# The expert part of a mixture kernel, scheduled in twos with plain expert numbers

**Profile.** How to read it: one execution, slowest core, us unless ns; L and a number is a source line. 1 busy time by engine, 2 the same in 40 slices (tenths; PEclk the granted TensorE clock), 3 DMA queues, 4 the chain that set the end, 5 groups by cost and what they waited for, 6 DMA issues and landing times.

```text
span 125.0 us, 4093 instructions
## 1 busy us (share of the span) xinstructions
PE 114.0 (91%) x1411; PEld 90.1 (72%) x1411; DVE 81.6 (65%) x216; ACT 83.4 (67%) x218; POOL 69.5 (56%) x112
## 2 busy tenths in 40 slices
PE   6998999999999999999897999899999999999631
PEld 6897778989897998889786976465766576666310
DVE  1069999976335658888999362254677566756871
ACT  4057425676864286489997595989987989799310
POOL 2059999523100389291983000768987788778360
PEclk9999999999999999999999999999999999999995
DMA  2999200000000000000314555225211211121122
GB/s 53 279 357 277 76 0 0 5 0 8 5 0 8 0 5 0 5 0 0 60 29 83 100 98 98 45 46 104 66 50 42 84 42 46 44 76 55 42 84 84
DMA packets 9841, 7.68 MB, mean 61 GB/s; under 512 B 992, under 2 KB 9568, under 8 KB 9824
## 3 DMA queue, kind: packets, MB, share of 16 engines
q1 hardware_dynamic: 9824, 7.44, 22.6%
HBM read 3.24 MB, written 2.10 MB: 43 GB/s over the span
## 4 chain that ended last, share of the span: by engine, by line
PE 71%; DVE 12%; ACT 5%; POOL 3%; issue 2%; DMA 2%; POOLq 1%; SPq 0%; DVEq 0%
PE ps L579 12%; PE ps L530 12%; PE ps L443 11%; PE ps L368 7%; PE ps L599 4%; PE ps L406 4%; PE ps L385 4%; PE ps L489 4%; PE ps L377 3%; PE ps L589 3%; POOL rstd L755 3%; PE ps L452 3%; DMA xs<-in_x 2%; DVE var L818 2%; DVE tm L823 2%
## 5 line engine op out<-in xcount | busy, mean ns | idle before, releaser
L721 ACT ACTIVATE h_s<-ps,b_sel,back_sel 128x256 f32<-128x256 f32 x64 | 31.0, 565 | 5.4 <-PE ps L530 5.3
L755 POOL TENSOR_TENSOR rstd<-var,minus_half 128x8 f32<-128x8 f32 x16 | 27.2, 1717 | 12.8 <-DVE var L818 12.8
L793 POOL TENSOR_TENSOR w_s<-w_all,w_sel 128x64 f32 (+1 forms) x64 | 17.8, 303 | 13.2 <-DVE onehot_w L1043 11.7
L802 POOL TENSOR_TENSOR zr_s<-zv_s,minus_half 128x4 f32<-128x4 f32 x16 | 16.1, 1008 | 8.0 <-DVE zv_s L1061 8.0
L368 PE MATMUL ps<-consts,xs 128*128 128x128 f32 x128 | 17.9, 292 | 0.7 <-DVE xs L924 0.5
L530 PE MATMUL ps<-tl_split,w_split 128*128 128x256 f16 x128 | 18.1, 275 | 0.2 <-issue 0.2
L579 PE MATMUL ps<-h_s,w_s 128*64 128x256 f32 x128 | 17.3, 392 | 1.0 <-POOL w_s L793 0.6
L368 PEld LDWEIGHTS ps<-consts,xs 128*128 128x128 f32 x128 | 16.2, 202 | 2.2 <-issue 0.9
L443 PE MATMUL ps<-V,T 64*64 64x65 f32 (+1 forms) x448 | 17.1, 221 | 0.1
L1054 DVE SCALAR_TENSOR_TENSOR z_s<-ps,b_mix,tl_cm 128x256 f32<-128x256 f32 x16 | 7.7, 484 | 13.7 <-PE ps L579 13.7
L623 ACT ACTIVATE sq<-ps 128x512 f32<-128x512 f32 x16 | 9.6, 598 | 9.9 <-PE ps L368 9.8
(11 more groups left out here) (131 smaller groups left out, 186.5 us busy)
## 6 DMA issues: line engine op xcount, KB each, us to landing
xs<-in_x SPq DMA_DIRECT2D x8, 256.0 KB, 4.9
tl_split<-tl_half SPq DMA_DIRECT2D x32, 64.0 KB, 2.1
out_y<-xs SPq DMA_DIRECT2D x16, 128.0 KB, 1.7
w_all<-in_w SPq DMA_DIRECT2D x3, 256.0 KB, 6.5
smalls<-in_smalls SPq DMA_DIRECT2D x1, 178.0 KB, 5.6
consts<-in_consts SPq DMA_DIRECT2D x1, 105.5 KB, 4.3
consts<-in_consts SPq DMA_DIRECT2D x1, 64.0 KB, 1.9
```

What stands on the lines that cost most here:

```text
L721: a = nc.scalar.activation(h_s[:, r, b, k, :], ps_h[r][:, at:at + TOK], ACT.Gelu, scale=of_pair(back_sel, 2 * i + b)[:, k:k + 1], bias=of_ ...
L755: nc.gpsimd.tensor_tensor(rstd[:, n, j, :], var[:, n, j, :], minus_half[:, 0:4 * HP], ALU.pow)\
L793: a = nc.gpsimd.tensor_tensor(w2_s[:, r, b, k, :], w2_all[:, bass.ds(e, 1), :].rearrange("f e c -> f (e c)"), of_pair(w_sel, 2 * i + b)[:, ...
L802: nc.gpsimd.tensor_tensor(zr_s[:, r, :], zv_s[:, r, :], minus_half[:, 0:4], ALU.pow).then_inc(s_zr, 1)
```

**Old kernel.**

| what | value |
|---|---|
| time, median of 3 runs | 127.41 us (127.04 to 127.82) |
| profiled execution: its own time | 126.81 us |
| profiled execution: span | 125.0 us |
| PE busy | 114.0 us (91%) |
| PEld busy | 90.1 us (72%) |
| ACT busy | 83.4 us (67%) |
| DVE busy | 81.6 us (65%) |
| POOL busy | 69.5 us (56%) |
| granted TensorE clock, mean | 0.989 of full speed |
| first products (L530) | 75.4 to 114.0 us of the span |

**Task.**

```python
# x: (32, 64, 16, 16). CR = 8, E = 8 experts, K = 2 of them for each image, F = 128.
def reference(x, ...):
    x = x + _L0_conv_ref(_ln_c(x), w1, b1, w2, b2)   # channel norm, covariance square root, gate
    t = _to_tokens(x)                                # (32, 256, 64)
    t = t + _L0_ffn_ref(_ln_t(t), Wr, br, W1, b1, W2, b2, gamma, beta)
    return _from_tokens(t, x)

def _L0_ffn_ref(x, Wr, br, W1, b1, W2, b2, gamma, beta):
    logits = jnp.mean(x, axis=1) @ Wr + br           # one routing decision for each image
    routing_weights = jax.nn.softmax(logits, axis=-1)
    expected_loads = routing_weights.sum(axis=0) * (N / B)
    scale = jnp.where(expected_loads > capacity, capacity / expected_loads, 1.0)
    routing_weights = jax.nn.softmax(routing_weights * scale, axis=-1)
    top_w, top_i = jax.lax.top_k(rw_tok, K)
    top_w = jax.nn.softmax(top_w, axis=-1)
    h = jax.nn.gelu(jnp.einsum('nd,edf->enf', xf, W1) + b1[:, None, :], approximate=False)
    y = jnp.einsum('enf,efd->end', h, W2) + b2[:, None, :]
    w_dense = jnp.zeros((N, E)).at[jnp.arange(N)[:, None], top_i].add(top_w)
    out = jnp.einsum('ne,end->nd', w_dense, y).reshape(B, S, D)
    return _layer_norm(out + x, gamma, beta)
```

**Modification.** The expert numbers are no longer packed: the 64 numbers stand in one row, held within 0 and 7 by the step that writes them, and one load reads the eight of two pairs into eight registers. TensorE's order goes by two pairs: two first products, two second ones, and four turns, with a first and a last stretch of their own. The second product and the turn back have two PSUM slots each, hidden values and scaled W2 four slots. ScalarE waits for the first products of one image instead of a pair. The register loops of ScalarE, VectorE and GpSimd are written out. In the routing the copy of the numbers to float, the packing step and its product are gone, and GpSimd reads its first numbers before the routing weights are known.

```diff
--- before.py
+++ after.py
+SLOTS = 4
 NS_STEPS = 3
 EPS_LN_C, EPS_LN_T = 1e-6, 1e-5
...
         w_sel = sb("w_sel", [128, BATCH, TOPK])
-        e_pack = sb("e_pack", [1, PAIRS], i32)
+        e_num = sb("e_num", [1, BATCH * TOPK], i32)
         warm = sb("warm", [1, 1])
 
-        w2_s = sb("w2_s", [128, 2, 2, TOPK, C])
-        h_s = sb("h_s", [128, 2, 2, TOPK, TOK])
+        w2_s = sb("w2_s", [128, SLOTS, 2, TOPK, C])
+        h_s = sb("h_s", [128, SLOTS, 2, TOPK, TOK])
         z_s = sb("z_s", [128, 2, TOK])
         zq_s = sb("zq_s", [128, 2, 4, C + 1])
...
@@ -191,8 +189,8 @@
         ps_b2 = bank(6)[:, 64:64 + PAIRS]
 
         ps_h = [ps[:, r * 1024:(r + 1) * 1024] for r in range(2)]
-        ps_y = bank(4)[:, 0:TOK]
-        ps_zc = bank(5)[:, 0:TOK]
+        ps_y = [bank(4 + r)[:, 0:TOK] for r in range(2)]
+        ps_zc = [bank(4 + r)[:, TOK:2 * TOK] for r in range(2)]
         ps_zt = [bank(6 + r)[:, 0:TOK] for r in range(2)]
 
 
...
@@ -255,7 +253,7 @@
         s_split = [sem(f"tokens_split{j}") for j in range(2 * GROUPS)]
 
         s_w2s = sem("w2_scaled")
-        s_h = sem("h_done")
+        s_h = sem("h_of_image_done")
         s_gelu = sem("gelu_done")
         s_y = sem("y_done")
         s_z = sem("z_done")
@@ -291,37 +289,18 @@
 
             return place(n, j).rearrange("t (a c) -> t a c", c=C)
 
-        def expert_numbers(engine, i):
-
-            packed = engine.value_load(of_pair(e_pack, i), min_val=0, max_val=E ** (2 * TOPK) - 1)
-            numbers = [engine.snap(packed // E ** n % E, min_val=0, max_val=E - 1) for n in range(2 * TOPK)]
-            return lambda b, k: numbers[b * TOPK + k]
-
-        def of_pair(a, i):
-
-            if isinstance(i, int):
-                return a[:, i:i + 1] if len(a.shape) == 2 else a[:, i, :]
-            return a[:, bass.ds(i, 1)] if len(a.shape) == 2 else a[:, bass.ds(i, 1), :].rearrange("q p t -> q (p t)")
-
-        def follows(i, n):
-
-            return not isinstance(i, int) or i >= n
-
-        def run(step, i, r):
-
-            if not isinstance(i, int) or 0 <= i < PAIRS:
-                step(i, r)
-
-        def over_pairs(engine, turn):
-
-            last = PAIRS - 2
-            for i in range(DEPTH):
-                turn(i, i % 2)
-            with engine.Fori(DEPTH, last, 2) as i:
-                for r in range(2):
-                    turn(i + r, r)
-            for i in range(last, PAIRS + DEPTH):
-                turn(i, i % 2)
+        def expert_numbers(engine_type, w):
+
+
+            at = w * 4 * TOPK
+            _, numbers = nc.values_load_multi_w_load_instructions(
+                e_num[:, at:at + 4 * TOPK], engines=[engine_type], min_val=0, max_val=E - 1,
+                skip_runtime_bounds_check_because="the step that writes them holds them within 0 and E - 1")
+            return numbers
+
+        def number_of(numbers, i, b, k):
+
+            return numbers[(i % 2) * 2 * TOPK + b * TOPK + k]
 
         def per_c(ap):
 
@@ -516,21 +495,21 @@
                 step(*at)
 
 
-            def hidden(i, r, numbers):
-
-
-                if follows(i, 2):
+            def hidden(i, numbers):
+
+                if i >= 2:
                     pe.wait_ge(s_gelu, i - 1)
-                pe.wait_ge(s_split[i // HP], 64)
+                if i % HP == 0:
+                    pe.wait_ge(s_split[i // HP], 64)
                 for b in range(2):
                     for k in range(TOPK):
                         at = (b * TOPK + k) * TOK
-                        e = numbers(b, k)
+                        e = number_of(numbers, i, b, k)
                         for part in range(2):
-                            mm = nc.tensor.matmul(ps_h[r][:, at:at + TOK],
+                            mm = nc.tensor.matmul(ps_h[i % 2][:, at:at + TOK],
                                                   w1_split[:, bass.ds(e, 1), part, :].rearrange("c e f -> c (e f)"),
                                                   tl_split[:, i, b, :], start=(part == 0), stop=(part == 1))
-                mm.then_inc(s_h, 1)
+                    mm.then_inc(s_h, 1)
 
 
             pe.wait_ge(s_rv, routed("sums_apart"))
@@ -540,26 +519,23 @@
             pe.wait_ge(s_rv, routed("softmax"))
             nc.tensor.matmul(ps_load, load_ones[:, :], r_w[:, :], start=True, stop=True).then_inc(s_rp, 1)
             keep_busy(8)
-            pe.wait_ge(s_rv, routed("image_pack"))
-            nc.tensor.matmul(ps_pack, i_pack[:, :], const("pair_pack", BATCH), start=True, stop=True).then_inc(s_rp, 1)
             pe.wait_ge(s_rv, routed("spread_numbers"))
             nc.tensor.matmul(ps_num, ones_f[0:BATCH, 0:E], spread[:, 0, :, :].rearrange("r b k -> r (b k)"),
                              start=True, stop=True).then_inc(s_rp, 1)
-            pe.wait_ge(s_rv, routed("pack"))
+            pe.wait_ge(s_rv, routed("numbers"))
             keep_busy(3)
-            numbers = expert_numbers(pe, 0)
+            numbers = expert_numbers(ON_PE, 0)
             pe.wait_ge(s_rv, routed("onehot"))
             nc.tensor.matmul(ps_b1, small("ffn_b1", E), onehot_t[:, :, :].rearrange("e b k -> e (b k)"),
                              start=True, stop=True)
             nc.tensor.matmul(ps_back, w1_back[:, :], onehot_t[:, :, :].rearrange("e b k -> e (b k)"),
                              start=True, stop=True).then_inc(s_rp, 1)
             pe.wait_ge(s_w1, 3)
-            hidden(0, 0, numbers)
+            hidden(0, numbers)
             pe.wait_ge(s_rv, routed("spread_weights"))
             nc.tensor.matmul(ps_wsel, ones_f[0:BATCH, :], spread[:, 1, :, :].rearrange("r b k -> r (b k)"),
                              start=True, stop=True).then_inc(s_rp, 1)
-            numbers = expert_numbers(pe, 1)
-            hidden(1, 1, numbers)
+            hidden(1, numbers)
             pe.wait_ge(s_rv, routed("onehot_weights"))
             for b in range(2):
                 for k in range(TOPK):
@@ -568,48 +544,71 @@
             mm.then_inc(s_rp, 1)
 
 
-            def mix(i, r):
+            def mix(i):
 
                 pe.wait_ge(s_gelu, i + 1)
                 pe.wait_ge(s_w2s, i + 1)
-                if follows(i, 1):
-                    pe.wait_ge(s_z, i)
+                if i >= 2:
+                    pe.wait_ge(s_z, i - 1)
+                if i >= 4:
+                    pe.wait_ge(s_o, i - 3)
                 for k in range(TOPK):
                     for b in range(2):
-                        mm = nc.tensor.matmul(ps_y[b * C:(b + 1) * C, :], w2_s[:, r, b, k, :], h_s[:, r, b, k, :],
-                                              start=(k == 0), stop=(k == TOPK - 1))
+                        mm = nc.tensor.matmul(ps_y[i % 2][b * C:(b + 1) * C, :], w2_s[:, i % SLOTS, b, k, :],
+                                              h_s[:, i % SLOTS, b, k, :], start=(k == 0), stop=(k == TOPK - 1))
                 mm.then_inc(s_y, 1)
 
-            def turn_z(i, r):
+            def turn_z(i):
 
                 pe.wait_ge(s_z, i + 1)
-                if follows(i, 2):
+                if i >= 2:
                     pe.wait_ge(s_zn, i - 1)
                 for h in range(2):
-                    mm = nc.tensor.transpose(ps_zt[r][:, h * HALF:(h + 1) * HALF], z_s[:, r, h * HALF:(h + 1) * HALF],
+                    at = slice(h * HALF, (h + 1) * HALF)
+                    mm = nc.tensor.transpose(ps_zt[i % 2][:, at], z_s[:, i % 2, at], const("ident"))
+                mm.then_inc(s_zt, 1)
+
+            def turn_out(i):
+
+                pe.wait_ge(s_zn, i + 1)
+                if i >= 2:
+                    pe.wait_ge(s_o, i - 1)
+                if i + 2 < PAIRS:
+                    pe.wait_ge(s_z, i + 3)
+                for h in range(2):
+                    mm = nc.tensor.transpose(ps_zc[i % 2][:, h * HALF:(h + 1) * HALF], zn_s[:, i % 2, h, :],
                                              const("ident"))
-                mm.then_inc(s_zt, 1)
-
-            def turn_out(i, r):
-
-                pe.wait_ge(s_zn, i + 1)
-                if follows(i, 1):
-                    pe.wait_ge(s_o, i)
-                for h in range(2):
-                    mm = nc.tensor.transpose(ps_zc[:, h * HALF:(h + 1) * HALF], zn_s[:, r, h, :], const("ident"))
                 mm.then_inc(s_zc, 1)
 
             pe.wait_ge(s_rv, routed("b2_mix"))
-
-            for i in range(1, PAIRS + DEPTH):
-                r = i % 2
-                if 2 <= i < PAIRS:
-                    hidden(i, r, numbers)
-                run(mix, i - 1, 1 - r)
-                if i + 1 < PAIRS:
-                    numbers = expert_numbers(pe, i + 1)
-                run(turn_out, i - 4, r)
-                run(turn_z, i - 2, r)
+            numbers = expert_numbers(ON_PE, 1)
+            for n in range(2):
+                hidden(2 + n, numbers)
+                mix(n)
+            numbers = expert_numbers(ON_PE, 2)
+            turn_z(0)
+            turn_z(1)
+            for a in range(4, PAIRS - 2, 2):
```

(208 more changed lines are left out.)

**Outcome.** New time over old: 1.038, so slower.

The changed kernel takes 132.2 us (median of 4 runs, 132.0 to 132.43) against 127.25 us before (median of 4 runs, one more than stood behind the 127.41 above): a ratio of 1.038 (95% interval 1.034 to 1.042). It is 3.8% slower. The forecast was 125.2 us, faster than before, so it missed the direction.

A forecast was written before the change was run, and what follows sets the result against it. TensorE was taken to set the middle's pace (2.48 us a turn), ScalarE close behind at 2.33. Gains of 0.6 (middle), 0.8 (start) and 1.0 (end) made 2.4 us, 2.2 kept: 125.2 us, between 123.6 and 127.2.

The forecast's parts named there:

- Divisions fall away and a load serves two pairs: Middle of the expert part: about 2.45 us a pair instead of 2.50, 0.6 us gained over about twelve pairs.
- 0.15 us between 0.37 for the turn back and 0.22 for the turn to tokens: Middle, TensorE: equal work in both turns, the 0.15 us between them standing right behind reading and dividing of expert numbers.
- the wait behind the second of two second products: Middle: the last two transposes of two turns wait for that sum, so no more gain; no size given.
- GpSimd's numbers come early, Gelu starts sooner: Start: number handling leaves the path, Gelu starts after one image; 0.8 us gained.
- the first turn order helps: Start: the first turn order puts first products where Gelu starts; part of the 0.8 us gained.
- The last sum is turned at once: End: the new order turns the last sum at once; 1.0 us gained, perhaps less where VectorE's steps pile up.
- The distance of 1.47 us between the last sum and its square: End: 1.47 us for a turn of 0.22, since two other pairs' work stood between.
- The strongest way to the other side: Middle: dear load of eight and two-pair chain, TensorE waiting 0.6 us in seven double turns; 129.0 us; slower: 0.07.

**Why the prediction was wrong.**

The main cause: the order in twos costs 6.2 us, and the rest of the change, which gains 1.4 us, can't pay for it. With everything else of the change kept and only the order of one pair a turn put back on all engines, the kernel took 125.54 us (0.989 of the kernel before); with the order in twos it takes 132.2 (1.038). With the numbers changed alone, in the old kernel, it took 124.99 us (0.985), a gain of 2.0 us; the intervals of these two gains overlap. The largest piece of the 6.2 us, as the traces show it, is that the order in twos puts TensorE's turn to tokens close behind the second product whose sum it needs: TensorE waits for that sum, 2.73 us in the last stretch and about 0.3 in each middle double turn. In the old order the first and second products of other pairs stand between the two, and no turn to tokens waits for its sum. Slower first products in the middle and a longer idle at the start make up the rest.

Where the 6.2 us lie, by stage. Three traces are compared, from the first expert product to the last output step: that of the changed kernel, that of its copy in the order of one pair, and that of the copy with double turns in the middle alone. From the second to the first this stretch grew by 5.9 us (45.7 to 51.6).

- **Middle (pairs 6 to 13), 1.3 us.** Four double turns took 5.2 to 5.3 us each (21.1 together), two single ones 4.95 (19.8 for eight). Double turns put back in the middle alone, with all else in the order of one pair, cost 1.4 us (1.000 against 0.989). In the double turn from 95.43 us the four turns took 1.20 us where twice two take 1.00, since they hold a wait of about 0.3 us for the sum behind the second of two second products. Its sixteen first products took 2.23 us to the start of the second ones (2.09 to 2.23 in the four double turns), where twice eight took 1.94. Its second products took 0.14 us less than two single ones (1.88 against 2.02). Together this is the 0.35 us a double turn.
- **Start, 1.6 us.** From the first expert product to the first products of pair 6, with the same work done by then, the changed kernel took 14.25 us, the copy with single turns there 12.68. The largest piece is an idle TensorE of 1.15 us before the first products of pair 2, where the copy has 0.32 before its first second product.
- **End, 3.0 us.** From the end of the last middle turn, with the same work left, the changed order took 16.22 us to the last output step (111.33 to 127.55), the copy with single turns there 13.23. TensorE idled three times before a turn to tokens until VectorE's sum came, 1.55 + 0.59 + 0.59 = 2.73 us, and once, 1.01 us, until a normalisation had read the PSUM place that the last turn to tokens writes. All idle times of this stretch add up to 6.1 us in the changed order and 3.4 with single turns, which are not free of waits for normalisations either. That this stretch carries a part is also shown by a run: with another order of it the changed kernel took 130.4 us instead of 132.2.

The spans of the two traces differ by 7.7 us, 1.8 more than that. The expert part began 0.9 us later in the changed kernel's trace (75.97 against 75.07), but in eight traces that start lay between 74.85 and 75.97 without a link to the order, and the wait for the last store to land was 2.3 us, against 1.4. What sets these two is open; they are in single traces, and the medians differ by less, 6.2 us by the ratios. The kernel with double turns in the middle alone, which differs from the changed one only in start and end, is 4.8 us faster by the ratios; the traces have 1.6 + 3.0 = 4.6 for the two.

Point by point:

1. *Divisions fall away and a load serves two pairs: a pair falls from 2.50 to 2.45 us, 0.6 gained over twelve pairs.* Right in size for the numbers: in the old order a pair fell from 2.53 us (ten turns before) to 2.47 with the new numbers. It was read from the wrong row, though: 0.15 us between 0.37 for the turn back and 0.22 for the turn to tokens was put down to the divisions, but without any divisions the chain of waits still has 0.37 and 0.22; the time came out of the first products, 0.97 us to the start of the second ones instead of 0.97 to 1.09. The term failed for the order in twos, which was given the same 2.45 and takes 2.65 (5.31 for two pairs). The forecast named the wait behind the second of two second products as a reason why no more could be gained, and gave it no price in the sum; it is about 0.3 us in each double turn.
2. *GpSimd's numbers come early, Gelu starts sooner: 0.8 us gained at the start.* Right in size for this part, and partly by luck: with the numbers changed alone the first second product came 3.18 us behind the first expert product, 4.09 before, but 0.43 of these 0.91 us came from TensorE's own queue, which no longer reads and divides between the first two pairs. The step that failed is the sentence that the first turn order helps, by putting first products there. In the changed kernel these products wait for the second bias, ready at 78.93 us, and then for a load of eight of 0.61 us on TensorE's own queue with nothing left for the engine to do; they start at 79.86 although the Gelu that they need had ended at 78.62. In the old order the same load hides behind a second product that starts as soon as the bias is there. With that the start lost 1.6 us against single turns instead of gaining.
3. *The last sum is turned at once: 1.0 us gained at the end.* This step failed with the largest error: the end lost 3.0 us against single turns. The distance of 1.47 us between the last sum and its square was put down to the work of two other pairs. TensorE's timeline of the kernel before shows that half of it was a wait:

```profile
118.67 0.44 PE L599 MATMUL ps<-consts,zn_s 128*128 128x128 f32 x2 [0.72 <-DVE zn_s L1065]
118.95 0.38 PE L589 MATMUL ps<-consts,z_s 128*128 128x128 f32 x2
```

The last turn to tokens (L589) needs that same normalisation of two pairs before, since it writes the PSUM place which the normalisation reads. So it could have started 0.28 us sooner and no more, as long as that normalisation stood where it did. In the changed kernel the distance from the last sum to its square still was 0.92 us (122.70 to 123.62), with TensorE idle 1.01 us for the same reason. And "at once" for every pair of the end takes the other work out of the gaps, so that TensorE idles in front of each of the last four turns to tokens. The forecast looked at the one chain of the last pair and not at what the queue does for the pairs 12 to 14.
4. *The strongest way to the other side: a dear load of eight and waits in double turns, 0.6 us in each of seven, 129.0 us.* Its kind was half right. The load does take twice the time (0.60 us), but in the middle it ran behind the second products and cost nothing that shows: the kernel with that load in the old order is the fastest. The double turns were dearer, by 0.35 us each and not 0.6, and the end, which was counted as a gain even in this bad case, held the larger loss. So the measured 132.2 us lies beyond even this case, whose own sum is loose: seven times 0.6 less the 1.8 of start and end, put on the 127.4 of before, is 129.8 and not 129.0.

GpSimd looks guilty in the changed kernel's chain of waits: its roots and scalings make up 15% of it over the span, and stand in it through the whole middle. With the root replaced by a step of 0.20 us instead of 1.01 (the last normalisation left out) a double turn still took 5.21 us and the time fell by only 0.9 us. Its share is in the end, where one sum stood behind two normalisations: TensorE's wait for that sum fell from 1.55 to 0.58 us.

The wait for a sum inside a middle double turn stands in front of a turn back, and comes from the place of the data in PSUM: the turn back now shares a bank with the second product, so it has to wait until the sum has read that bank. The turn to tokens two steps on needs the same sum, so at most the 0.2 to 0.3 us of that turn back could be filled without the shared bank, an estimate from the rows above. The Trainium skill, "PSUM — Partial Sum Buffer", section "PSUM bank collisions raise a hardware error", asks for semaphores by bank and quadrant and not by address; no run here took the wait away, so that its price apart from the order is not measured. That the shared banks cost little or nothing by themselves is shown: the kernel with them in the order of one pair took 125.54 us (0.989), and the one without them, with the plain numbers alone, 124.99 (0.985), with intervals that overlap.

What stays open is what either of the two pieces of the middle (the wait, and the slower first products) would give back if it alone were taken away, since they are told apart by the trace only and by no run; the same holds of the idle at the start. Open too is whether some order in twos with a better start and end would beat single turns. An end with the last four pairs in double turns too took 130.4 us, 1.8 less than the change by the ratios, and is still 4.5 us behind single turns.

**What to carry to other kernels.**

An engine that takes its steps in order can hide the making of an input only behind other steps, so before work is batched in twos, check for each consumer what stands between it and its producer; here the batch removed that distance and cost about 0.3 us in each middle double turn and 0.59 to 1.55 us at three places of the end. A gap on the chain of the last item is no proof of waste: look at whose work fills it, and at what else the next step still waits for. When a change has two parts, price and judge them apart, since a gain of 1.5% from one was hidden here by a loss of 5% from the other.

**What the runs showed of the hardware.**

**A load of eight registers took two to three times as long as a load of one.** One number took 0.30 us on TensorE's queue and eight took 0.59 to 0.60; on GpSimd's queue one took 0.29 and eight 0.80, with single ones from 0.57 to 0.92. It cost nothing that shows where TensorE had work queued (2.48 us a turn with the load in it). Where it had none, its full length stood in the open: 0.61 of the 1.15 us for which TensorE sat idle before the first products that followed such a load.

**In these traces TensorE's queue paces matmuls whose weight address comes from a register, unless it has run ahead.** Each of the first products has an address step of 46 ns in the queue. The timeline of weight loads in the changed kernel, where the queue had waited for a sum just before:

```profile
95.42 2.03 PEld L509 LDWEIGHTS ps<-tl_split,w_split 128*128 x16
```

and with single turns, where the queue had got ahead during the second product and the turns:

```profile
96.08 0.86 PEld L509 LDWEIGHTS ps<-tl_split,w_split 128*128 x8
```

Narrower views of the two stretches give the single starts. In the first, the loads stand 0.12 to 0.13 us apart, but for one of 0.20 between the two pairs; in the second they stand 0.11 apart. The sixteen address steps of the first run from 95.3 to 97.3 us, beside the loads (95.4 to 97.4), as if the two took turns; the eight of the second ran from 94.7 to 95.6 us, during the second product of the turn before, and so ahead of their loads at 96.08. The Trainium skill, "Perfetto Trace Analysis", section "Tensor Engine Instruction (MATMUL, LD_WEIGHTS)", has the sequencer ready for the next instruction once the last is pushed to the wait queue; the steps at 94.7 to 95.6 us, before their loads, agree with it. That the queue's pace is what slows the first stretch is read from this order of starts; no run took the address steps away.
